# Two expert FFNs whose token rows are turned by transposing DMA transfers instead of TensorE

### Which function is being tuned?

```python
x = x + 0.5 * ffn(layernorm(x), Wr, W1, W2)      # x: 4 x 2048 x 256
x = x + attn(layernorm(x), Wqkv, bqkv, Wout, bout, Wg, bg)
x = x + 0.5 * ffn(layernorm(x), Wr, W1, W2)

def ffn(x, Wr, W1, W2):                           # 8 experts, 256 -> 1024 -> 256
    xf = x.reshape(8192, 256)
    topk_probs, topk_experts = top_k(softmax(xf @ Wr), 2)
    y = zeros_like(xf)
    for e in range(8):
        mask = topk_experts == e
        gate = sum(where(mask, topk_probs, 0.0), axis=-1)
        vals, idx = top_k(where(any(mask, axis=-1), gate, -inf), 2560)
        g = where(isfinite(vals), vals, 0.0)
        y = y.at[idx].add(g[:, None] * (relu(xf[idx] @ W1[e]) @ W2[e]))
    return y
```

### Which lines change?

VectorE now splits the normalised rows into fp16 halves before they are turned (one copy, one subtraction), into a new buffer `parts`. SyncE turns each half tile with one transposing DMA transfer, SBUF to SBUF, two per tile, once the tile two before has finished its first product. Normalising and splitting move one tile ahead, and list loads and gathers with them; the gather of tile n + 3 is issued before the scatter of tile n. In the second FFN two tiles stand before the loop, the counting moves from before tile 0 into it, and SyncE loads all tails. Eight of the matmuls that run before tile 0 are dropped, and the last tiles are nested in one another's conditions.

```diff
-    xT = [[m.sb(f"xT{b}{h}", [P, KD, SLOTS], FP16) for h in two] for b in two]
+    parts = [m.sb(f"parts{b}", [P, HALVES, 2, D], FP16) for b in two]
+    xT = [m.sb(f"xT{b}", [P, 2, KD, SLOTS], FP16) for b in two]
...
-    psT = m.ps("psT")
...
     def tile_loop(eng, body, between=None):
 
 
-        with eng.Fori(0, FULL_TILES // 2) as i:
+        peeled = 0 if spare_rows else 1
+        for n in range(2 * peeled):
+            body(n, n // 2, n % 2)
+        with eng.Fori(peeled, FULL_TILES // 2) as i:
             for b in two:
                 body(2 * i + b, i, b)
         if between is not None:
             between()
-        for n in range(FULL_TILES, TILES):
-            used = eng.value_load(c["in_use"][0:1, n:n + 1], min_val=0, max_val=1)
-            with eng.If(used > 0):
+        with ExitStack() as nested:
+            for n in range(FULL_TILES, TILES):
+                used = eng.value_load(c["in_use"][0:1, n:n + 1], min_val=0, max_val=1)
+                nested.enter_context(eng.If(used > 0))
                 body(n, n // 2, n % 2)
...
+            def turn_tokens(i, b, n):
+                sp.wait_ge(split[b], i + 1)
+                sp.nop(nofuse=True)
+                if n is not None:
+                    sp.wait_ge(hidden[PAIRS_F - 1], n + 1)
+                sp.nop(nofuse=True)
+                for h in two:
+                    sp.dma_start_transpose(
+                        xT[b][:, :, :, h * P:(h + 1) * P].rearrange("p a k n -> p (a k) n"),
+                        parts[b][:, h, :, :].rearrange("p a d -> p (a d)")).then_inc(turned[b], 16)
+
             def tile(n, i, b):
-                if follows(n, 2):
-                    sp.wait_ge(normal[b], i + 1)
-                    load_entries(wanted[b], n + 2, wanted_in[b])
+                start = first_entry(n)
+                if follows(n, 3):
+                    later = first_entry(n + 3)
                 for h in two:
                     sp.wait_ge(added[b][h], 16 * i)
-                load_entries(entry[b], n, entry_in[b])
+                sp.nop(nofuse=True)
+                load_entries(entry[b], n, entry_in[b], start)
+                if follows(n, 3):
+                    sp.wait_ge(normal[1 - b], i + b + 1)
+                    sp.nop(nofuse=True)
+                    load_entries(wanted[1 - b], n + 3, wanted_in[1 - b], later)
+                if follows(n, 2):
+                    turn_tokens(i + 1, b, n)
...
-                load_tails(sp, range(EXPERTS // 2))
+                rows = load_tails(sp, range(EXPERTS))
+            turn_tokens(0, 0, None)
+            load_entries(wanted[0], 2, wanted_in[0])
+            turn_tokens(0, 1, None)
+            if not spare_rows:
                 sp.wait_ge(tail_ready, 1)
+                sp.wait_ge(wanted_in[0], 32)
                 for e in range(EXPERTS):
-                    sp.dma_start(tail_rows(sp, e), tail[:, e, :, :]).then_inc(tail_out, 16)
+                    sp.dma_start(rows[e], tail[:, e, :, :]).then_inc(tail_out, 16)
                 sp.wait_ge(tail_out, 16 * EXPERTS)
             tile_loop(sp, tile)
...
             def gather(i, b):
                 pool.wait_ge(source_ready[b], i + 1)
-                pool.wait_ge(turned[b], i)
+                pool.wait_ge(split[b], i)
...
             def tile(n, i, b):
-                if follows(n, 2):
-                    gather(i + 1, b)
...
-                for t in range(n + 1, min(n + 3, TILES)):
+                for t in range(n + 1, min(n + 4, TILES)):
                     for h in two:
                         pool.wait_ge(x_in[t % 2][h], 16 * (t // 2 + 1))
+                for t in range(n + 1, min(n + 3, TILES)):
+                    pool.wait_ge(turned[t % 2], 32 * (t // 2 + 1))
...
+            gather(1, 0)
...
-            def turn_tokens(i, b):
-                pe.wait_ge(normal[b], i + 1)
-                pe.wait_ge(xT_hi[1 - b], i + b)
-                pe.wait_ge(xT_lo[1 - b], i + b)
-                for k in range(KD):
-                    for h in two:
-                        ins = pe.transpose(psT[:, k * SLOTS + h * P:k * SLOTS + (h + 1) * P],
-                                           x[b][:, h, k * P:(k + 1) * P], c["ident"][:, :])
-                ins.then_inc(turned[b], 1)
...
-                pe.wait_ge(xT_hi[b], i + 1)
-                pe.wait_ge(xT_lo[b], i + 1)
+                pe.wait_ge(turned[b], 32 * i + 32)
...
-                if follows(n, 1):
-                    turn_tokens(i + b, 1 - b)
+                if not spare_rows and isinstance(n, int) and n == 0:
+                    count_under()
...
@@ -1113,17 +1139,10 @@
                     pe.matmul(psH[0][:, :], c["w1"][:, 0, 0, 0:P], c["w1"][:, 0, 0, 0:2 * SLOTS], start=True, stop=True)
 
             stir(STIR_FFN)
-            turn_tokens(0, 0)
-            if not spare_rows:
-                count_under()
-            stir(STIR)
             tile_loop(pe, tile)
...
-            def tokens_hi(i, b):
-                act.wait_ge(turned[b], i + 1)
-                act.activation(xT[b][0][:, :, :].rearrange("p k n -> p (k n)"), psT[:, :],
-                               ACT.Copy).then_inc(xT_hi[b], 1)
-
...
-                    if f2 < 2 and follows(n, 1):
-                        normalise(i + b, 1 - b, f2)
-                if follows(n, 1):
-                    tokens_hi(i + b, 1 - b)
+                    if f2 < 2 and follows(n, 2):
+                        normalise(i + 1, b, f2)
...
-            def tokens_lo(i, b):
-                dve.wait_ge(xT_hi[b], i + 1)
-                dve.tensor_tensor(xT[b][1][:, :, :].rearrange("p k n -> p (k n)"), psT[:, :],
-                                  xT[b][0][:, :, :].rearrange("p k n -> p (k n)"),
-                                  ALU.subtract).then_inc(xT_lo[b], 1)
+            def split_tokens(i, b):
+                dve.wait_ge(normal[b], i + 1)
+                dve.wait_ge(turned[b], 32 * i)
+                dve.tensor_copy(parts[b][:, :, 0, :], x[b][:, :, :]).then_inc(high_ready[b], 1)
+                dve.wait_ge(high_ready[b], i + 1)
+                dve.tensor_tensor(parts[b][:, :, 1, :], x[b][:, :, :], parts[b][:, :, 0, :],
+                                  ALU.subtract).then_inc(split[b], 1)
...
-                if follows(n, 1):
-                    tokens_lo(i + b, 1 - b)
+                if not spare_rows and isinstance(n, int) and n == 0:
+                    finish_tails()
                 if follows(n, 2):
-                    sources(i + 1, b)
+                    split_tokens(i + 1, b)
+                if follows(n, 3):
+                    sources(i + 1 + b, 1 - b)
...
-                    if e >= 2:
-                        dve.wait_ge(under_summed, e - 1)
...
+            def finish_tails():
+                link = Chain(dve, counting, 2)
                 dve.wait_ge(under_summed, EXPERTS)
...
             for b in two:
                 sources(0, b)
-            tokens_lo(0, 0)
+            split_tokens(0, 0)
+            split_tokens(0, 1)
+            sources(1, 0)
             if not spare_rows:
                 fill_tails()
             tile_loop(dve, tile)
```

More of the change, by code:

```diff
@@ L934, in ffn_phase @@
     wanted_in, source_ready, normal = both("wanted_in"), both("source_ready"), both("normal")
-    entry_in, turned, xT_hi, xT_lo = both("entry_in"), both("turned"), both("xT_hi"), both("xT_lo")
+    entry_in, high_ready, split, turned = both("entry_in"), both("high_ready"), both("split"), both("turned")
     summed, y_ready = both("summed"), both("y_ready")
@@ L948, in ffn_phase @@
         number = m.sb("number", [P, SLOTS])
-        under = [m.sb(f"under{b}", [P, HALVES, SLOTS], BF16) for b in two]
+        under = [m.sb(f"under{e}", [P, HALVES, SLOTS], BF16) for e in range(EXPERTS)]
         one = m.sb("one", [P, 1], BF16)
@@ L971, in load_tails @@
     def load_tails(eng, experts):
+        rows = {}
         for e in experts:
-            eng.dma_start(tail[:, e, :, :], tail_rows(eng, e)).then_inc(tail_in, 16)
+            rows[e] = tail_rows(eng, e)
+            eng.dma_start(tail[:, e, :, :], rows[e]).then_inc(tail_in, 16)
+        return rows
     def follows(n, by):
@@ L981, in _, with first_entry, load_entries @@
         def _(sp):
-            def load_entries(dst, n, done):
-                start = sp.value_load(c["start_of"][0:1, bass.ds(n, 1)], min_val=0, max_val=LIST_PAD)
+            def first_entry(n):
+                return sp.value_load(c["start_of"][0:1, bass.ds(n, 1)], min_val=0, max_val=LIST_PAD)
+            def load_entries(dst, n, done, start=None):
+                if start is None:
+                    start = first_entry(n)
                 sp.dma_start(dst[:, :, :],
                              list_d[bass.ds(start, SLOTS), :].rearrange("(h p) e -> p h e", p=P)).then_inc(done, 16)
+            def turn_tokens(i, b, n):
[8 more added lines that the diff above has]
+                        parts[b][:, h, :, :].rearrange("p a d -> p (a d)")).then_inc(turned[b], 16)
```

(33 more changed lines are left out.)

### Where does the old version spend its time?

How to read it: one execution, slowest core, us unless ns; L and a number is a source line. 1 busy time by engine, 2 the same in 40 slices (tenths; PEclk the granted TensorE clock), 3 DMA queues, 4 the chain that set the end, 5 groups by cost and what they waited for, 6 DMA issues and landing times. The chain is left out here.

```text
span 2965.1 us, 87444 instructions
## 1 busy us (share of the span) xinstructions
PE 2585.5 (87%) x27219; PEld 2214.8 (75%) x27220; DVE 1651.9 (56%) x4590; ACT 1671.5 (56%) x3653; POOL 1688.6 (57%) x1902
## 2 busy tenths in 40 slices
PE   5559999999999585788888888868859999999997
PEld 4439999899998353677777777746639999989996
DVE  6753333333332585799999999958833333333332
ACT  6734444444444364788889888947714444444443
POOL 5754444444444343688888888836744444444444
PEclk7569999999999798899999999989969999999999
DMA  7623333333333487444444444425413333333332
GB/s 246 199 67 47 48 49 48 49 50 47 50 48 50 127 205 167 99 91 95 100 92 98 103 85 108 91 90 198 168 30 50 49 49 48 50 48 50 49 48 45
DMA packets 430350, 254.37 MB, mean 86 GB/s; under 512 B 251672, under 2 KB 407962, under 8 KB 429980
## 3 DMA queue, kind: packets, MB, share of 16 engines
q1 hardware_dynamic: 364760, 179.57, 24.3%
q0 software_dynamic: 60800, 72.93, 15.4%
q10 hardware_dynamic: 4676, 0.54, 0.1%
HBM read 162.31 MB, written 98.97 MB: 88 GB/s over the span
## 5 line engine op out<-in xcount | busy, mean ns | idle before, releaser
L1183 DVE SCALAR_TENSOR_TENSOR ffn_hT<-ffn_psH,ffn_hT 128x512 f16<-128x512 f32 x544 | 376.2, 692 | 1011.2 <-ACT ffn_hT L1145 1011.2
L1079 PE MATMUL ffn_psH<-ffn_xT,const_w 128*128 128x256 f16 x6528 | 735.7, 273 | 0.0
L1093 PE MATMUL ffn_psY<-const_w,ffn_hT 128*128 x6528 | 734.9, 273 | 0.0
L1079 PEld LDWEIGHTS ffn_psH<-ffn_xT,const_w 128*128 x6528 | 639.0, 98 | 75.5 <-issue 1.3
L1093 PEld LDWEIGHTS ffn_psY<-const_w,ffn_hT 128*128 128x128 f16 x6528 | 638.7, 98 | 72.4
L1156 ACT ACTIVATE ffn_y<-ffn_psY,ffn_entry 128x256 f32<-128x256 f32 x272 | 113.9, 469 | 626.8 <-PE ffn_psY L1093 619.8
L1145 ACT ACTIVATE ffn_hT<-ffn_psH 128x512 f16<-128x512 f32 x544 | 324.4, 597 | 231.8 <-PE ffn_psH L1079 231.5
L1906 ACT ACTIVATE att_prob<-att_psS,att_shift 128x192 f32<-128x192 f32 x1024 | 346.9, 422 | 81.2 <-DVE att_probG L1970 79.3
L1692 POOL TENSOR_TENSOR att_probT<-att_prob,att_probT 128x512 f16<-128x512 f32 x320 | 370.6, 1158 | 25.6
L417 POOL DMA_INDIRECT scratch_list<-route_entry,route_slot_i x256 | 246.7, 963 | 159.2 <-issue 92.3
L1026 POOL DMA_INDIRECT scratch_acc<-ffn_y,ffn_entry x136 | 218.6, 1608 | 172.1 <-ACT ffn_y L1156 148.9
(11 more groups left out here) (201 smaller groups left out, 4285.9 us busy)
## 6 DMA issues: line engine op xcount, KB each, us to landing
att_k<-scratch_ks SPq DMA_DIRECT2D x192, 96.0 KB
route_w<-in_L_ffn_W SPq DMA_DIRECT2D x16, 1024.0 KB, 6.4
att_v<-scratch_vs SPq DMA_DIRECT2D x32, 408.0 KB, 3.4
scratch_vs<-qkv_vrow SPq DMA_DIRECT2D x16, 544.0 KB, 4.8
att_v<-scratch_vs SPq DMA_DIRECT2D x32, 272.0 KB, 3.8
att_v<-scratch_vs SPq DMA_DIRECT2D x64, 136.0 KB, 3.7
route_x<-in_L_attn_hidden_states SPq DMA_DIRECT2D x16, 512.0 KB, 7.7
scratch_acc<-in_L_attn_hidden_states SPq DMA_DIRECT2D x16, 512.0 KB, 9.3
```

The source lines that it names most:

```text
L1079: ins = pe.matmul(psH[f2][:, f * SLOTS:(f + 1) * SLOTS], w1[:, wh, k * FFN + col:k * FFN + col + P], xT[b][xh][:, k, :], start=(k == 0 and ...
L1093: ins = pe.matmul(psY[b][:, h * D:(h + 1) * D], hT[b][hh][:, f, h * P:(h + 1) * P], w2[:, wh, f * D:(f + 1) * D], start=(f == 0 and (wh, h ...
L1183: dve.scalar_tensor_tensor(hT[b][1][:, 2 * f2:2 * f2 + 2, :].rearrange("p f n -> p (f n)"), psH[f2][:, :], 0.0, hT[b][0][:, 2 * f2:2 * f2 ...
```

### What were the times without the change?

| quantity | before |
|---|---|
| time, median of 3 runs | 2964.95 us (2964.53 to 2966.42) |
| the profiled execution's own time, its span | 2966.84 us, 2965.1 us |
| TensorE matmul busy | 2585.5 us (87%) |
| VectorE busy | 1651.9 us (56%) |
| ScalarE busy | 1671.5 us (56%) |
| GpSimd busy | 1688.6 us (57%) |
| first FFN's tiles on TensorE | from 218 to about 960 us |
| second FFN's tiles on TensorE | from 2203 to 2948 us |
| TensorE transposes inside those two stretches | 40.86 us busy in each |

### What did the forecast say?

The prediction took TensorE, never idle in the two FFNs, to bound them: 2965 us, less 60 us for transposes taken off it, plus 5 us at the FFNs' starts, gives 2910 us, range 2896 to 2945.

### Did it help?

Change in run time: -1.6%.

| kernel | median of its runs | ratio to the kernel before, 95% interval |
|---|---|---|
| before | 2965.68 us (2964.53 to 2966.70) | |
| changed | 2917.57 us (2916.47 to 2921.57) | 0.9842 [0.9827, 0.9857] |

The change makes the kernel 48.1 us faster, 1.6%.

What follows compares the result with a forecast made beforehand.

Steps and rivals of the forecast that it cites:

- What bounds the FFNs: Inside the two FFNs: TensorE sets the pace, busy for all of 200 us at clock 1.00; ScalarE, VectorE, GpSimd under half.
- The main term: Every FFN tile, 136 in all: four transposes leaving TensorE save 0.44 us each, 60 us on the path that sets the end.
- The rate of the transfers: DMA engines, each tile: two transposing transfers take 2 to 5 us beside 3.5 us in use, and must fit into 10.48 us.
- The way to a slower kernel: Transfers cost what q0's packets do: 12.3 us a tile, DMA pacing the FFNs, about 3155 us; slower by over 0.2%: chance 0.17.
- The starts, 5 us for both FFNs: First tile of each FFN: the turn is not hidden and eight matmuls are gone, some 5 us added in all.
- My own 3 us for each FFN: First tile of each FFN: about 3 us charged for the unhidden turn and the eight dropped matmuls.
- the delay of the first pair of transfers: Before tile 0 of each FFN: the pair put at twice the 2.0 us in which a 4 KB list load lands.

### Why was the prediction right in the main, and where it was off?

Forecast were 2910 us, from 2896 to 2945; measured were 2917.57.

- **What bounds the FFNs: right.** TensorE was busy for 200 of 200 us at full clock before and after. What leaves its queue leaves the time.
- **The main term, 136 tiles x 0.44 us = 60 us off TensorE: right.** It is the main cause of the outcome. A tile went from 10.92 to 10.48 us, and the 132 tiles from the third on (66 in each FFN) gave 58.4 us. With four unread transposes put back on TensorE and all else left as changed, the kernel took 2975.4 us, 56 us more than changed (each against the kernel before), and a tile lasted 10.92 us again. So the gain is TensorE's freed time. Rows prepared two tiles ahead and gathers ahead of the scatter did not give it; that they are needed to hide the longer way through the DMA engines is likely, but no run took them away.
- **The rate of the transfers: right that they fit, too high in size.** I put 2 to 5 us a tile; they took 1.26 us of all 16 DMA engines, beside gathers and scatters at 34%. The way to a slower kernel, in which their packets cost the 137 ns of the gathers' and scatters' and the tile takes 12.3 us, did not come about: the packets took 18 ns, and with every transfer made twice the tile still lasted 10.48 us.
- **The starts, 5 us for both FFNs: mis-sized; this is the step that failed.** (My own 3 us for each FFN make 6.) Until the third tile began they cost 12.2 us net, 4.5 in the first FFN and 7.7 in the second. The 60 us count the four tiles before that too, 1.8 us, so beside them the term should have been 14.0 us.
  - First FFN: I counted the delay of the first pair of transfers (put at 4 us, and 4.0 us it was, from issue at 216.87 us to the product at 220.87). Tile 0 started 2.4 us later than before. Its first product then took 2.7 us longer, at half clock, as TensorE had sat idle before it; the two tiles without transposes gave 0.9 us back. Behind the clock stood a second hold, which would have cost nearly as much: the third tile's list load is issued behind the first pair, and its gather, its normalising and, by ScalarE's order, part of tile 0's relu come later. With TensorE kept busy before tile 0 the product ran at full clock, but tile 2 began only 0.7 us earlier; with the list load moved ahead as well, 2.8 us earlier.
  - Second FFN: I put the moved counting at nothing. It delayed the write of the lists' tails, the first entries landed late, and TensorE waited 5.31 + 2.96 us in tile 1. With the counting put back before tile 0, that start was 5.5 us shorter and the kernel took 2911.89 us.
- **Not foreseen: the end.** From the last product to the end of the span it is 3.1 us less. Conditions put side by side again gave 1.6 us of that back in the trace; the rest is not explained. By luck this gain hid a part of what the starts cost.

By the profiles: -58.4 + 12.2 - 3.1 - 1.0 (all other stretches) = -50.3 us, of the 50.4 us between the two spans.

### What carries over to other kernels?

On an engine that is never idle, price a move by what it takes from that engine for each tile; the engines that take the work over need only fit their rate into the period, which their busy shares show. Then price the start apart: follow each queue's order through the first two tiles. Work that is moved into tile 0, such as the counting here, can hold up what tile 1 needs, and nothing hides it there (8.3 us of waits). If TensorE idles ahead of its first tile, its clock can fall, as here; to keep it up pays only where no other wait stands behind it (2.7 us off the product, 0.7 us off the start).

### What did the runs show of the hardware that was not expected?

- A pair of transposing transfers (128 x 512 fp16 each, SBUF to SBUF) held SyncE's queue for 2.5 to 2.6 us and took 1.26 us of all 16 DMA engines; the first pair of each FFN was in use 4.0 us after its issue.
- After 3.69 us in which TensorE was idle, its granted clock was 0.50 from 220 to 225 us, 1.2 of 2.4 GHz, and the first product took 8.15 us in place of 5.41. Idle time of 0.50 us ahead of the same product left the clock at 1.00. The windows view of the changed kernel:

```profile
215.00:220.00 5.00, 2.18 (x11) 0.78 (x8) 2.24 (x4) 1.80 (x3) 0.70 (x1) 0.97 0.41 99
220.00:225.00 5.00, 4.13 (x20) 2.88 (x21) 0.86 (x2) 0.60 (x1) 1.54 (x2) 0.50 0.38 71
```

The Trainium skill, page "TensorE: Matmul & The Clock Gate", section "Part 1: The HAM clock gate", says that the throttled clock is TensorE's default state and that activity releases it; the traces agree: with 17 more matmuls before it the clock was 1.00 in the same 5 us, and the product took 5.41 us.
